# Mixing in float32 on four 64x64 tiles instead of split matmuls on the whole array

**Trace summary.** How to read it: one execution, slowest core, us unless ns; L and a number is a source line. 1 busy time by engine, 2 the same in 40 slices (tenths; PEclk the granted TensorE clock), 3 DMA queues, 4 the chain that set the end, 5 groups by cost and what they waited for, 6 DMA issues and landing times.

```text
span 316.4 us, 6087 instructions
## 1 busy us (share of the span) xinstructions
PE 309.5 (98%) x1474; PEld 251.3 (79%) x1474; DVE 261.4 (83%) x291; ACT 227.7 (72%) x347; POOL 138.5 (44%) x272
## 2 busy tenths in 40 slices
PE   7999999999999999999999999999999999999993
PEld 7679778888888888888888888888888888888872
DVE  5575998888879788888889988898879889789883
ACT  5647777788766777778778777778867777778663
POOL 5410698744544433434434444444553544433400
PEclk9599999999999999999999999999999999999999
DMA  7778678899999999899999999999989899996687
GB/s 224 226 240 287 226 258 311 335 336 357 359 349 353 360 367 373 325 352 352 351 359 383 373 343 353 348 360 346 367 332 392 352 353 342 359 351 277 279 328 276
DMA packets 31090, 104.53 MB, mean 330 GB/s; under 512 B 3444, under 2 KB 4724, under 8 KB 23385
## 3 DMA queue, kind: packets, MB, share of 16 engines
q1 hardware_dynamic: 31010, 104.29, 88.7%
q10 hardware_dynamic: 72, 0.15, 0.1%
HBM read 36.26 MB, written 33.55 MB: 221 GB/s over the span
## 4 chain that ended last, share of the span: by engine, by line
PE 97%; DVE 1%; ACT 0%; issue 0%
PE bank L414 57%; PE bank L456 9%; PE bank L458 9%; PE bank L457 9%; PE bank L422 4%; PE bank L542 2%; PE bank L475 1%; PE bank L464 1%; PE bank L513 1%; PE bank L531 1%; PE bank L470 0%; PE bank L490 0%; DVE table L867 0%; PE bank L480 0%; DVE x_lo L878 0%
## 5 line engine op out<-in xcount | busy, mean ns | idle before, releaser
L644 ACT ACTIVATE conv_sb<-bank 128x512 f32<-128x512 f32 x128 | 76.2, 596 | 64.7 <-PE bank L414 60.6
L355 POOL COPY a_diag<-table 64x64 f32 (+1 forms) x128 | 59.7, 466 | 122.1 <-PE bank L422 99.7
L778 DVE TENSOR_TENSOR x_lo<-x_sb,x_hi 128x2064 fp32r<-128x2064 f32 x31 | 71.6, 2310 | 17.3 <-ACT x_hi L637 16.9
L414 PE MATMUL bank<-x_hi,toep_hi 128*128 128x512 f32 x256 | 84.4, 411 | 0.3 <-DVE x_lo L878 0.3
L365 POOL COPY a_dup<-table 64x128 f32 (+1 forms) x128 | 70.7, 553 | 28.3 <-DVE table L867 10.9
L414 PE MATMUL bank<-x_lo,toep_hi 128*128 128x512 f32 x256 | 80.8, 397 | 0.0
L414 PE MATMUL bank<-x_hi,toep_lo 128*128 128x512 f32 x256 | 80.5, 396 | 0.0
L795 DVE TENSOR_TENSOR ybuf<-ybuf 128x1024 fp32r<-128x1024 f32 x62 | 76.7, 1238 | 1.1
L664 ACT ACTIVATE out_sb<-bank,beta 128x512 f32<-128x512 f32 x93 | 63.4, 685 | 4.7 <-DMA out<-out_sb 1.8
L637 ACT ACTIVATE x_hi<-x_sb 128x2064 fp32r<-128x2064 f32 x31 | 59.7, 1927 | 5.1 <-DMA x_sb<-in_x 4.7
L414 PEld LDWEIGHTS bank<-x_hi,toep_lo 128*128 128x128 f32 x256 | 48.3, 189 | 12.1
(11 more groups left out here) (96 smaller groups left out, 168.3 us busy)
## 6 DMA issues: line engine op xcount, KB each, us to landing
ybuf<-conv_sb SPq DMA_DIRECT2D x128, 256.0 KB, 5.1
x_sb<-in_x SPq DMA_DIRECT2D x31, 1032.0 KB, 7.6
out<-out_sb SPq DMA_DIRECT2D x29, 1024.0 KB, 7.6
out<-out_sb SPq DMA_DIRECT2D x8, 256.0 KB, 2.5
x_sb<-in_x SPq DMA_DIRECT2D x2, 516.0 KB, 8.4
out_sb<-conv_sb SPq DMA_DIRECT2D x8, 128.0 KB
out<-x_sb SPq DMA_DIRECT2D x4, 256.0 KB, 3.4
x_sb<-in_toep SPq DMA_DIRECT2D x1, 640.0 KB, 6.7
```

The source lines that it names most:

```text
L355: nc.gpsimd.tensor_copy(a3_diag[rows, par, :, C * h + NH * e:C * h + NH * e + NH], table[0][C * e:C * e + C, here, h, :]).then_inc(comp_in, 1)
L414: last = mm(o, w[:, d, g, :], v[:, par, g, :, d:d + J], start=i + d == 0, stop=i + d == 3)
L644: nc.scalar.activation(conv_sb[:, par, g, :], conv_ps[g % banks][:, :], ACT.Copy).then_inc(conv_out, 1)
L778: nc.vector.tensor_tensor(x_lo[:, par].rearrange("p g s j -> p (g s j)"), x_sb[:, par].rearrange("p g s j -> p (g s j)"), x_hi[:, par].rea ...
```

**Timings so far.**

| what | value |
|---|---|
| time, median of 3 | 317.94 us |
| the profiled execution: its own time, its span | 318.25 us, 316.4 us |
| TensorE matmul busy | 309.5 us (98%) |
| VectorE busy | 261.4 us (83%) |
| ScalarE busy | 227.7 us (72%) |
| GpSimd busy | 138.5 us (44%) |
| DMA | 104.53 MB, mean 330 GB/s, 88.7% of 16 engines |
| chain that ended last | PE 97%; L414 (conv) 57%, L456 to L458 (mixing) 27%, L422 (composing) 4% |
| DMA issues, us to landing | y from `conv_sb`, 256 KB: 5.1; x, 1032 KB: 7.6; out, 1024 KB: 7.6 |

**Reference program.**

```python
# x: (128 samples, 64 channels, 1024 positions), float32; cond: (128, 128)
x = x + conv1d(x, w, taps=9, pad=4, groups=4) + (cond @ c_weight.T + bias)[:, :, None]
for n in (1, 2, 3):                      # three dynamic 1x1 convolutions
    h = gelu(cond @ W0[n] + b0[n]); h = gelu(h @ W1[n] + b1[n])
    att = softmax(h @ W2[n] + b2[n])                  # (128, 8)
    m = einsum('bk,koi->boi', att, weight[n])         # a 64x64 matrix per sample
    x = x + einsum('boi,bih->boh', m, x) + (att @ bias_k[n])[:, :, None]
```

**Patch.**

`mix` takes y and the matrices in float32 as they are. Each sample's 64x64 matrix is multiplied with 64 partitions of y at a time, on the four 64x64 tiles of the array, two samples together; the second sample's halves come out with the halves exchanged, which the host puts back. The parts of y and of the matrices are gone, and with them their copies and subtractions; the composed matrices are copied from PSUM by VectorE. `compose` works on the same tiles. Mixing now runs for q - 1 after the four groups of conv of q, not between them, and composing after it. The y of a turn has three buffers instead of two for the end, where the conv of the last two turns comes ahead of the last three mixings, and the last store goes in halves of two samples.

```diff
@@ SBUF
-        ybuf = sb("ybuf", [128, 2, 3, S * QP * J], F32R)
+        y_sb = sb("y_sb", [128, 3, QP, S, J])
-        a3_diag = sb("a3_diag", [128, 2, PR, 2 * C])
-        a21_dup = sb("a21_dup", [128, 2, PR, 2, C])
-        mix_hi = sb("mix_hi", [128, 2, S, 128], F32R)
-        mix_lo = sb("mix_lo", [128, 2, S, 128], F32R)
+        a3 = sb("a3", [128, 2, PR, C])
+        a21 = sb("a21", [128, 2, PR, C])
+        mixw = sb("mixw", [128, 2, S, C])
@@ TensorE
             def compose(q, par):
                 pe.wait_ge(comp_in, MATS * q + MATS)
-                wait(pe, mixlo_set, 2 * (q - 1))
+                if not isinstance(q, int) or q > 0:
+                    pe.wait_ge(conv_out, 4 * min(q, NQ - 1) + 4 if isinstance(q, int) else 4 * q + 4)
...
+                pe.sem_inc(tiles_clear, 1)
                 for pr in range(PR):
-                    last = mm(comp_ps[par][:, 128 * pr:128 * pr + 128],
-                              a21_dup[:, par, pr].rearrange("p r c -> p (r c)"), a3_diag[:, par, pr, :],
-                              start=True, stop=True)
-                last.then_inc(comp_done, 1)
+                    for h, r in ((0, 0), (1, 1), (0, 1), (1, 0)):
+                        rows = slice(C * h, C * h + C)
+                        last = mm(comp_bank(q, h)[C * r:C * r + C, C * pr:C * pr + C], a21[rows, par, pr, :],
+                                  a3[rows, par, pr, :], start=True, stop=True)
+                        if pr == PR - 1:
+                            last.then_inc(comp_done, 1)
-            def mix(q, par, s):
...
-                m_hi, m_lo = mix_hi[:, par, s, :], mix_lo[:, par, s, :]
-                v_hi, v_lo = y_hi[:, par, :, s, :], y_lo[:, par, :, s, :]
-                o = mix_bank(q, s)[:, :].rearrange("p (h j) -> p h j", h=QP)
-                mm(o, m_hi, v_hi, start=True, stop=False)
-                mm(o, m_lo, v_hi, start=False, stop=False)
-                mm(o, m_hi, v_lo, start=False, stop=True).then_inc(mix_done, 1)
+            def mix(q, it, par, p, at, halves=1):
+                if p == 0:
+                    pe.wait_ge(moved[par], 16 * G * it + 16 * G)
+                    pe.wait_ge(mixw_set, 2 * q + 2)
...
+                    wait(pe, out_act, 2 * (q - 1) + p + 1)
+                    wait(pe, out_dve, 2 * (q - 1) + p + 1)
+                pe.sem_inc(tiles_clear, 1)
+                m = QP // halves
+                for e in range(halves):
+                    into = pair_banks(q, p) if e == 0 else bank[2:4]
+                    for i in range(2):
+                        for r in range(2):
+                            rows, to = slice(C * r, C * r + C), C * (r ^ i)
+                            o = into[i][to:to + C, 0:m * J].rearrange("p (h j) -> p h j", h=m)
+                            mm(o, mixw[rows, par, 2 * p + i, :], y_sb[rows, at, m * e:m * e + m, 2 * p + i, :],
+                               start=True, stop=True).then_inc(mix_done, 1)
...
-            def step(q, par):
+            def step(q, par, it_prev):
                 for g in range(G):
                     conv(q, par, g)
...
-                    mix(q - 2, par, g)
-                    if g == 1:
-                        compose(q - 1, 1 - par)
+                for p in range(PR):
+                    mix(q - 1, it_prev, 1 - par, p, 1 - par)
+                compose(q, par)
...
+            for q in (NQ - 2, NQ - 1):
+                for g in range(G):
+                    conv(q, q % 2, g)
+            for p in range(PR):
+                mix(NQ - 3, NQ // 2 - 2, 1, p, 1)
+            compose(NQ - 2, 0)
+            mix(NQ - 2, NQ // 2 - 1, 0, 0, 0)
+            compose(NQ - 1, 1)
+            mix(NQ - 2, NQ // 2 - 1, 0, 1, 0)
+            mix(NQ - 1, NQ // 2 - 1, 1, 0, 2)
+            mix(NQ - 1, NQ // 2 - 1, 1, 1, 2, halves=2)
@@ ScalarE, a turn
+                x_high(q + 1, it_next, 1 - par)
+                for g in range(G):
+                    conv_copy(q, it, par, g)
+                for p in range(PR):
+                    finish(q - 1, it_prev, 1 - par, p)
@@ VectorE, a turn
-                    x_low(q + 1, 1 - par)
-                y_high(q - 1, it_prev, 1 - par, 0)
-                finish(q - 2, it - 1, par, 1)
-                y_low(q - 1, 1 - par, 0)
-                mix_low(q - 1, 1 - par)
-                y_high(q - 1, it_prev, 1 - par, 1)
-                y_low(q - 1, 1 - par, 1)
+                mats_copy(q - 1, 1 - par)
+                x_low(q + 1, 1 - par)
+                for p in range(PR):
+                    finish(q - 1, it_prev, 1 - par, p)
@@ SyncE, a turn
+                load(q + 2, par)
+                move(q, par, 0, par)
+                if not isinstance(q, int) or q >= 2:
+                    store(q - 2, par)
                 for g in range(1, G):
+                    move(q, par, g, par)
```

More of the change, by code:

```diff
@@ L93, in cond_resid_kernel, with comp_bank, pair_banks @@
         bank = [ctx.enter_context(nc.psum_tensor(f"bank{i}", [128, 512], F32)) for i in range(8)]
[L94 to L100, removed]
+        conv_ps = bank[0:4]
+        def comp_bank(q, h):
+            return bank[6 + h if isinstance(q, int) and q == 0 else 2 + h]
+        def pair_banks(q, p):
             if isinstance(q, int) and q == NQ - 2:
-                return (conv_ps[2], conv_ps[3], mix_ps[0], mix_ps[1])[s]
+                return (bank[0:2], bank[6:8])[p]
             if isinstance(q, int) and q == NQ - 1:
-                return (conv_ps[0], conv_ps[1], comp_ps[0], comp_ps[1])[s]
-            return mix_ps[s % 2]
+                return (bank[4:6], bank[0:2])[p]
+            return (bank[6:8], bank[4:6])[p]
         def result(q, par, s):
             if isinstance(q, int) and q == NQ - 1:
-                return x_sb[:, 0].rearrange("p g s j -> p (g s j)")[:, s * QP * J:(s + 1) * QP * J]
+                return last_out[:, s * QP * J:(s + 1) * QP * J]
             return out_sb[:, par, s, :]
@@ L153, in cond_resid_kernel @@
         vcol = sb("vcol", [C + 1, B])
-        vdup = sb("vdup", [B, G, 2, CG])
+        vdup = sb("vdup", [B, 2, C])
         beta = sb("beta", [128, B])
         x_sb = sb("x_sb", [128, 2, G, S, JX])
+        last_out = x_sb[:, 0].rearrange("p g s j -> p (g s j)")[:, 0:S * QP * J]
         x_hi = sb("x_hi", [128, 2, G, S, JX], F32R)
@@ L227, in cond_resid_kernel @@
         MATS = 8
[L229 to L233, removed]
+        TILES = 4
         def wait(eng, s, value):
@@ L248, in store, with move @@
             def store(q, par):
-                sp.wait_ge(out_dve, q + 1)
-                sp.wait_ge(out_act, 3 * q + 3)
+                sp.wait_ge(out_dve, 2 * q + 2)
+                sp.wait_ge(out_act, 2 * q + 2)
                 sp.dma_start(out_h[bass.ds(q * 128, 128), :],
                              out_sb[:, par].rearrange("p s n -> p (s n)")).then_inc(stored[par], 16)
-            def move(q, par, g):
-                if g == 0:
-                    wait(sp, ylo_set, 2 * q - 2)
+            def move(q, par, g, at):
+                if g == 0 and at < 2:
+                    wait(sp, mix_done, 2 * TILES * q - 2 * TILES)
                 sp.wait_ge(conv_out, 4 * q + g + 1)
-                sp.dma_start(y_sb[g::G, par].rearrange("p h s j -> p h (s j)"),
+                sp.dma_start(y_sb[g::G, at].rearrange("p h s j -> p h (s j)"),
                              conv_sb[:, par, g, :]).then_inc(moved[par], 16)
@@ L290, in _ @@
             for g in range(G):
-                move(0, 0, g)
+                move(0, 0, g, 0)
             def step(q, par):
[L294 to L300, removed]
+                sp.wait_ge(xhi_set, q + 1)
+                sp.wait_ge(xlo_set, q + 1)
+                load(q + 2, par)
+                move(q, par, 0, par)
+                if not isinstance(q, int) or q >= 2:
+                    store(q - 2, par)
                 for g in range(1, G):
-                    move(q, par, g)
+                    move(q, par, g, par)
             for q in range(1, PEEL):
@@ L308, in _ @@
                 step(2 * it + 1, 1)
[L309 to L332, removed]
+            move(NQ - 2, 0, 0, 0)
+            store(NQ - 4, 0)
+            for g in range(1, G):
+                move(NQ - 2, 0, g, 0)
+            for g in range(G):
+                move(NQ - 1, 1, g, 2)
@@ new lines, in _ @@
+            n = 2 * QP * J
+            for q in range(NQ - 3, NQ):
+                for p in range(PR):
+                    sp.wait_ge(out_act, 2 * q + p + 1)
+                    sp.wait_ge(out_dve, 2 * q + p + 1)
+                    dst = out_h[q * 128:q * 128 + 128, n * p:n * p + n]
+                    if q < NQ - 1:
+                        src = out_sb[:, q % 2, 2 * p:2 * p + 2, :].rearrange("p s n -> p (s n)")
+                        sp.dma_start(dst, src).then_inc(stored[q % 2], 16)
+                    elif p == 0:
+                        sp.dma_start(dst, last_out[:, 0:n]).then_inc(stored[1], 16)
+                    else:
```

(207 more changed lines are left out.)

115 lines of the change are left out of this document (6 added, 109 removed).

**Outcome.** Faster: a run takes 5.3% less time than it did.

The changed kernel takes 300.71 us (median of four runs, 299.98 to 304.06) where the kernel before takes 318.06 (317.52 to 319.48): ratio 0.947, interval 0.939 to 0.955, so 17.3 us less.

The account below looks back on a forecast made before the run. DMA engines were to bound the loop at about 8.4 us a turn, from 8.88, with TensorE needing only 8.0; 30 turns x 0.45 = 13.5 us saved and nothing for the end gave 304 us, range 296 to 312.

Parts of the forecast that it names:

- Mixing and composing: TensorE in the loop: eight float32 matmuls in two rounds, 2 x 0.88 = 1.8 us a turn, and composing two rounds of 0.11, 0.2.
- Changing tiles: TensorE in the loop: 0.4 us a turn for changing tiles, a guess.
- The bound on the transfers: DMA in the loop: transfers do not shrink and are busy 0.95 of 8.88 us, so a turn ends at about 8.4 us.
- Half of TensorE's gain is lost: Loop: with the DMA engines as bound, half of TensorE's gain is lost, leaving 30 turns x 0.45 = 13.5 us.
- The new end: After the loop: shortens mixing but still stores three turns' results; given nothing.
- a TensorE turn of 8.0 us: TensorE in the loop: 5.6 convolution + 1.8 mixing + 0.2 composing + 0.4 changing tiles = 8.0 us a turn.
- The rival: Mixing: tiles run only two at a time, mixing 3.5 and composing 0.44 us, turn 9.9, kernel near 348 us; chance one in eight.

**Why the prediction was right, and where it was loose.**

**The main cause** is that four 64x64 tiles multiply at once in float32, which cut TensorE's work in the loop: a turn of four samples took 8.86 us of unbroken matmuls before, and TensorE needs 7.95 us for it now. Mixing fell from 12 matmuls, 2.8 us, to one block of 1.88 to 1.95 us, composing from 0.44 to 0.23 us. With the second sample of each pair made to wait for the first, so that no pair has its four tiles at once, and all else of the change kept, the kernel took 345.66 us (one run): not faster by 17 but slower by 27 than before. How much of TensorE's gain arrives is then set by the transfers, and by an order of the work that does not hold mixing up.

**Mixing and composing.** The prediction put them at 1.8 and 0.2 us from the price of a float32 composing and from four 32-row tiles that overlapped; no row had shown column tiles. They took 1.9 and 0.23.

**Changing tiles.** It guessed 0.4 us a turn. In the run with half of x loaded, where TensorE never waits, a turn of 7.95 us less 24 convolution matmuls at 1.41/6 = 0.235 us (5.64), two rounds of mixing at 0.88 each (four times a float32 composing of 128 columns, 0.22) and 0.23 for composing leaves 0.3 us, by this estimate. The Trainium skill's page TensorEngine Tiling (Array Packing), under Key Properties, says that a change of tiling mode drains TensorE. The trace does not show a drain by itself; it leaves at most these 0.3 us for the two changes of a turn.

**The bound on the transfers.** It expected the DMA engines to hold the turn at 8.4 us, from a busy share of 0.95 in 8.88 us. The turn took 8.31 us at a share of 1.00 and 378 GB/s. With half of x left unloaded, 0.53 of 3.15 MB a turn less, TensorE's waits vanished and the kernel took 290.74 us; with a third of the convolution left out instead, it got no shorter (303.31 us, one run, whose transfers reached only 363 GB/s); with the stores put behind the moves of y, the turn was 8.29 us (the whole kernel 304.70 us, longer outside these turns). So the bytes are what the loop now waits for.

**The loose steps.** The forecast was 304 us, and 300.71 came. "Half of TensorE's gain is lost" was too much: of 8.86 - 7.95 = 0.91 us a turn 0.55 stayed, and 0.36, four tenths, were lost. With 27 turns that is 15.0 us, and 17.0 up to the last matmul of the convolution, where 13.5 were forecast for 30 turns. The new end, which was given nothing, brought 1.2 us.

**The step that was missing.** The prediction took it that a TensorE turn of 8.0 us is enough to reach the transfers' limit. In the kernel before, with only one of three mixing products left out, TensorE's work was as short (8.86 - 4 x 0.234 = 7.9 us), and yet it took 308.61 us, with turns of 8.56 us at 367 GB/s. So TensorE's shorter work alone is worth 9.5 of the 17.3 us. Nor was the rest the subtractions on VectorE: with those for y and for the matrices cut to narrow strips as well (the high copies of y stayed), VectorE's load fell by a third and the time was 307.89 us. In both of these runs TensorE waited for ScalarE's copies out of two mixing banks. In the chain of waits such a copy stands behind ScalarE's split of the next x, and this behind the load of x, 8.49 us in the turn that was looked at; loads of x make up 24% and 27% of the two chains. So in the old order the transfers reach TensorE by another way, and the turn stays at 8.5 us and not at 8.31. The remaining 8 us or so, 6.9 of them in 27 turns, therefore go to what else the change moved: mixing in one block behind the convolution, four PSUM banks for it, copies out shared evenly by two engines and ahead of the next split, and the end. That the late x is what holds the old order is read from the chain; no run took these apart, so their shares stay open. The prediction had not asked whether the order would let TensorE reach the limit; that the change also brought such an order was luck in this step.

**The rival.** The strongest way to the other side was that the two row tiles of a sample, which write one PSUM bank, would take turns, with a turn of 9.9 us and 348 us in the end. It did not come about: both tiles of a sample and both of its neighbour, 16 records, took 1.88 us for two pairs, and one pair by itself, four matmuls, 1.09 us, as long as the two matmuls of one sample in the run where the second had to wait (1.08). The rule under Gotcha 1 of the Trainium skill's page TensorEngine Tiling (Array Packing), that different row tiles cannot access one PSUM bank at once, did not show here, where the two write different partitions of the bank. With the wait forced, mixing took three rounds instead of two, and the kernel 345.66 us; the rival's 348 us were for four rounds.

**What to carry to other kernels.**

When TensorE is 98% busy, look at the busy share of the next resource in that stage: it tells how much of a cut can be kept, here 0.55 of 0.91 us a turn, since the transfers stood at 0.95. A float32 product of 64x64 matrices on four tiles at once can cost less than three split products on the whole array, and subtractions that go with the splits are worth nothing while their engine is off the path, as here (308.61 and 307.89 us). Shortening one engine reaches the next limit only if the order of the work lets it: the same cut in the old order gave about half. Look there for work that stands behind a wait for a load, as the copy that freed a mixing bank did.

**What the runs showed of the hardware.**

Two row tiles wrote one PSUM bank, on different partitions, at the same time (four float32 matmuls of 512 columns in 1.09 us, where two took 1.08). A TensorE that stands idle can pay twice: in the run with a third of the convolution left out, mixing after pauses of 4.07 and 2.59 us took 3.31 and 3.64 us where it takes 1.95, with a mean granted clock of 0.66 in the stretch around the second, so partly at 1.2 and not 2.4 GHz. And bringing one kind of transfer ahead on a full queue made another late: moves of y 6.2 to 3.7 us to landing, loads of x 8.3 to 10.0, the turn unchanged (8.31 and 8.29 us).
